# Audio tower on eight cores: transfers split at multiples of 16 rows, later weights and tables, an earlier read of the deciding word, and a new order

## The edit

Loads and stores of 100 and 125 partitions are issued as two transfers, of 96 and 4 or of 112 and 13. `frames` becomes one tile, and the last four rows of clips 1 to 7 come in one transfer. The weights `wqk` and `bqk` go to ScalarE's queue. The tables of the integer part (`lut`, `steps`, `b1`, `b2`) leave ScalarE's queue and come from SyncE's, after the frames and ahead of `w2_i`. The mask comes ahead of the frames of clips 2 to 7. The word `rest_steps` is read into a register before the last waits on SyncE, TensorE and VectorE, and the last 13 rows of the last block are stored from ScalarE. All places are new; five fillers are added. The diff, with those place tuples that concern the front and the transfers:

```diff
+FRAMES_EVEN = FRAME // 16 * 16
+TB_EVEN = TB // 16 * 16
-PE_SPECTRUM = (0, 4, 8, 10, 13, 15, 18, 23)
+PE_SPECTRUM = (1, 4, 8, 11, 14, 17, 22, 27)
-PE_MEL = (3, 6, 12, 14, 21, 26, 29, 32)
+PE_MEL = (3, 7, 13, 19, 25, 28, 31, 33)
-PE_EMBED = (5, 9, 17, 20, 27, 30, 33, 35)
+PE_EMBED = (5, 10, 16, 23, 30, 34, 37, 39)
-PE_MEL_OUT = 1
+PE_MEL_OUT = 0
-PE_QKV = 7
+PE_QKV = 6
-PE_BASE = 37
+PE_BASE = 41
-PE_TURN = (11, 28, 40, 59, 89, 149, 219, 267)
+PE_TURN = (9, 24, 38, 50, 95, 137, 201, 254)
...
-FILL_AT = (23, 36, 36, 36, 36, 390, 390, 392, 395, 395, 395, 395, 396, 396, 396, 396, 396, 399, 399,
-    399, 402, 402, 402, 402)
+FILL_AT = (4, 4, 20, 38, 38, 38, 39, 40, 40, 391, 396, 396, 396, 396, 396, 398, 398, 398, 398, 398,
+    398, 398, 398, 399, 399, 402, 402, 402, 402)
-ACT_LOOKUP = 0
-ACT_TABLES = 32
+ACT_TABLES = 34
...
-DVE_OWN = 3
+DVE_OWN = 2
-DVE_KEYS = (4, 5, 7, 13, 18, 22)
+DVE_KEYS = (3, 5, 6, 7, 8, 9)
-DVE_MEL_TURNED = 2
+DVE_MEL_TURNED = 4
-DVE_QKV = 9
+DVE_QKV = 11
-DVE_LOOKUP = (8, 12, 14, 17, 19, 21, 23, 25)
+DVE_LOOKUP = (15, 18, 19, 20, 21, 23, 25, 27)
-DVE_BASE = 29
+DVE_BASE = 30
-DVE_STATS = (6, 11, 15, 16, 24, 26, 27, 28)
+DVE_STATS = (10, 13, 14, 17, 22, 24, 28, 29)
-DVE_NORM = (10, 20, 30, 43, 53, 87, 126, 152)
+DVE_NORM = (12, 16, 26, 35, 59, 81, 118, 146)
...
-SP_FIRST = (3, 8, 10, 18, 20, 29, 35, 41)
+SP_FIRST = (4, 6, 11, 18, 23, 30, 36, 42)
-SP_REST = (4, 9, 11, 19, 23, 30, 36, 42)
+SP_REST = (5, 10, 12, 20, 25, 31, 37, 44)
-SP_LOAD = (5, 6, 7, 12, 13, 14, 15, 16, 17, 21, 22, 24, 26, 27, 28, 31, 32, 33, 37, 38, 39, 43, 44,
-    45)
+SP_LOAD = (7, 8, 9, 13, 14, 15, 16, 17, 19, 21, 22, 24, 26, 27, 29, 33, 34, 35, 38, 39, 41, 45, 46,
+    47)
-SP_RESULT = (25, 34, 40, 46, 47, 48, 49, 50)
+SP_RESULT = (28, 32, 40, 43, 48, 49, 50, 51)
-SP_WEIGHTS = (0, 1, 2)
+SP_WEIGHTS = (0, 1, 2, 3)
-SP_END = 51
+SP_END = 52
...
-        STORES = ROWS + 1
+        STORES = 2 * (ROWS + 1)
         hidden = [(score_ps, 0, 0), (score_ps, 0, NT), (score_ps, 1, 0), (score_ps, 1, NT),
                   (logits_ps, 0, 0), (logits_ps, 1, 0)]
-        def if_more_steps(eng, rest_pass, last_wait=None):
-
-            more = eng.value_load(rest_steps[0:1, 0:1], min_val=0, max_val=1)
+        def load_more_steps(eng):
+
+            return eng.value_load(rest_steps[0:1, 0:1], min_val=0, max_val=1)
+
+        def if_more_steps(eng, more, rest_pass, last_wait=None):
+
             with eng.If(more > 0):
                 for s in range(REST_PASSES):
                     rest_pass(s)
 
-                sp.dma_start(frames[r][:], a["frames"][r]).then_inc(frames_in[r], 16)
+                even = slice(0, FRAMES_EVEN)
+                sp.dma_start(frames[even, r, :], a["frames"][r, even]).then_inc(frames_in[r], 16)
+
+            def load_frames_rest(first, last, done):
+
+                rest = slice(FRAMES_EVEN, FRAME)
+                sp.dma_start(frames[rest, first:last, :],
+                             a["frames"][first:last, rest].rearrange("r p n -> p r n")
+                             ).then_inc(done, 16)
 
             load_frames(0)
+            load_frames_rest(0, 1, frames_in[0])
             sp.wait_ge(weights_padded, 1)
             bring(mel_t[:, 0:MELS], "mel_t", mel_in)
             load_frames(1)
-            bring(wqk[:], "wqk", wqk_in)
-            bring(bqk_in[:], "bqk", wqk_in)
+            load_frames_rest(1, ROWS, frames_rest_in)
             bring(wv[:], "wv_t", wv_in)
-            for r in range(2, 4):
+            for rows in (slice(0, TB_EVEN), slice(TB_EVEN, TB)):
+                sp.dma_start(later_keys_f[rows, :], a["later_keys_t"][rows]).then_inc(causal_in, 16)
+            for r in range(2, ROWS):
                 load_frames(r)
-            bring(later_keys_f[:], "later_keys_t", causal_in)
-            for r in range(4, ROWS):
-                load_frames(r)
 
             def bring_weights(stage):
 
                 if stage == 0:
+                    for dst, src in ((lut_i[:], a["lut"].to_broadcast([128, CODES])),
+                                     (steps[:], a["steps"]), (b1_i[:], a["b1"]),
+                                     (b2[0:TB_EVEN], a["b2"].to_broadcast([TB_EVEN, D])),
+                                     (b2[TB_EVEN:TB], a["b2"].to_broadcast([TB - TB_EVEN, D]))):
+                        sp.dma_start(dst, src).then_inc(lookup_in, 16)
+                elif stage == 1:
                     bring(w2_i[:], "w2_t", w2_in)
-                elif stage == 1:
+                elif stage == 2:
                     bring(w1_i[:], "w1_t", w1_in)
                 else:
@@ -536,14 +556,18 @@
             def store(r):
 
                 if r == LAST:
+                    more_steps.append(load_more_steps(sp))
                     sp.wait_ge(result_half, 1)
-                    sp.dma_start(out[r, 0], result[:, r, 0]).then_inc(result_out, 16)
+                    for rows in (slice(0, TB_EVEN), slice(TB_EVEN, TB)):
+                        sp.dma_start(out[r, 0, rows], result[rows, r, 0]).then_inc(result_out, 16)
                     sp.wait_ge(result_ready, ROWS)
-                    sp.dma_start(out[r, 1], result[:, r, 1]).then_inc(result_out, 16)
+                    sp.dma_start(out[r, 1, 0:TB_EVEN], result[0:TB_EVEN, r, 1]
+                                 ).then_inc(result_out, 16)
                 else:
                     sp.wait_ge(result_ready, r + 1)
-                    sp.dma_start(out[r].rearrange("b p f -> p b f"), result[:, r]
-                                 ).then_inc(result_out, 16)
+                    for rows in (slice(0, TB_EVEN), slice(TB_EVEN, TB)):
+                        sp.dma_start(out[r, :, rows].rearrange("b p f -> p b f"), result[rows, r]
+                                     ).then_inc(result_out, 16)
 
             for t in range(SP_END):
                 for stage in due(SP_WEIGHTS, t):
@@ -564,7 +588,7 @@
                     sp.dma_start(out[r].rearrange("b p f -> p b f"), result[:, r]
                                  ).then_inc(rest_out, 16)
 
-            if_more_steps(sp, rest_pass, (rest_out, 16 * ROWS))
+            if_more_steps(sp, more_steps[0], rest_pass, (rest_out, 16 * ROWS))
 
 
         @block.tensor
-                pe.wait_ge(frames_in[r], 16)
                 if r == 0:
+                    pe.wait_ge(frames_in[r], 32)
                     pe.wait_ge(fourier_in, 16)
                 else:
+                    pe.wait_ge(frames_in[r], 16)
+                    pe.wait_ge(frames_rest_in, 16)
                     pe.wait_ge(power_ready, r)
-                mm(logits_ps[0:2 * BINS, 0, 0:NT], fourier[:], frames[r][:],
+                mm(logits_ps[0:2 * BINS, 0, 0:NT], fourier[:], frames[:, r, :],
                    start=True, stop=True).then_inc(spectrum_done, 1)
 
             def mel(r):
 
+            more_steps = []
+
             def codes_turn(r):
 
+                if r == LAST:
+                    more_steps.append(load_more_steps(pe))
                 pe.wait_ge(codes_ready, r + 1)
                 if r and r != LAST:
-                    elif s:
-                        pe.wait_ge(rest_result, s)
+                    else:
+                        pe.wait_ge(*((rest_result, s) if s else (result_ready, ROWS)))
                     for c in range(2):
                         last = mm(back_ps[:, 0, 0:REST_ROWS * NT], w1[:, c, j * 128:(j + 1) * 128],
                                   codes_t[:, c, rows, :].rearrange("p r n -> p (r n)"),
-            if_more_steps(pe, rest_pass)
+            if_more_steps(pe, more_steps[0], rest_pass)
 
 
         @block.scalar
         def _(act):
-                for dst, src in ((lut_i[:], a["lut"].to_broadcast([128, CODES])),
-                                 (steps[:], a["steps"]), (b1_i[:], a["b1"]),
-                                 (b2[:], a["b2"].to_broadcast([TB, D]))):
-                    act.dma_start(dst, src).then_inc(lookup_in, 16)
 
             act.dma_start(fourier[:], a["fourier"]).then_inc(fourier_in, 16)
             act.dma_start(embed_w[:], a["embed_w"]).then_inc(embed_in, 16)
             act.dma_start(ident[:], a["identity"]).then_inc(ident_in, 16)
+            act.dma_start(wqk[:], a["wqk"]).then_inc(wqk_in, 16)
+            act.dma_start(bqk_in[:], a["bqk"]).then_inc(wqk_in, 16)
             act.preload_act_table_set("natural_log")
             act.wait_ge(pool_consts, 1)
 
@@ -1080,8 +1104,6 @@
                 last.then_inc(above_act, 1)
 
             for t in range(ACT_END):
-                if t == ACT_LOOKUP:
-                    load_lookup()
                 if t == ACT_TABLES:
                     act.preload_act_table_set("exp_and_others")
                 for r in due(ACT_POWER, t):
                     signs(r, 2)
+            act.wait_ge(result_ready, ROWS)
+            act.dma_start(out[LAST, 1, TB_EVEN:TB], result[TB_EVEN:TB, LAST, 1]
+                          ).then_inc(result_out, 16)
 
 
-                pool.wait_ge(causal_in, 16)
```

(129 more changed lines are left out.)

## The program it belongs to

```python
# x: (64, 40000); 250 frames of 100 samples, hop 160; D = 192, 12 heads of 16
power = abs(rfft(frames * window)) ** 2                # 51 bins
out = log(power @ mel.T + 1e-6) @ dct.T @ w_proj + b_proj      # hid
h = h + attention(layernorm(h))      # causal, softmax over 250 frames, @ wo.T
q = clip(round(layernorm(h) / 0.02), -128, 127)        # integer codes
acc1 = q @ W1.T + b1                                   # F = 768
g_in = clip(round(acc1 * M1) - 10, -128, 127)
g_out = gelu_lut[g_in + 128]                           # 64 codes, by table
h = h + ((g_out + 120) @ W2.T) * 1e-4 + b2
```

## Baseline

| | |
|---|---|
| median of 3 runs | 203.69 us (203.27 to 203.96) |
| the profiled execution's own time | 203.09 us |
| its span on the slowest core (core 0) | 201.2 us; the others 199.6 to 200.5 us |
| TensorE matmul busy | 182.6 us, 91% |
| VectorE busy | 124.1 us, 62% |
| ScalarE busy | 128.8 us, 64% |
| GpSimd busy | 79.4 us, 39% |
| chain that ended last: TensorE, ScalarE, VectorE | 47%, 14%, 11% |
| chain: the load of an integer weight `w_i<-in_w_t` | 6% |

### Its profile

How to read it: one execution, slowest core, us unless ns; L and a number is a source line. 1 busy time by engine, 2 the same in 40 slices (tenths; PEclk the granted TensorE clock), 3 DMA queues, 4 the chain that set the end, 5 groups by cost and what they waited for, 6 DMA issues and landing times.

```text
span 201.2 us, 4676 instructions; the slowest of 8 cores (199.6 to 201.2 us)
## 1 busy us (share of the span) xinstructions
PE 182.6 (91%) x1597; PEld 141.6 (70%) x1597; DVE 124.1 (62%) x349; ACT 128.8 (64%) x282; POOL 79.4 (39%) x212
## 2 busy tenths in 40 slices
PE   6999888699789999999999999999999999989770
PEld 2647565588458977878887887778879879766450
DVE  7432879966109685465877665847468767625630
ACT  3213699537894888776858967879776676661220
POOL 5130592967234591124742155425513313301310
PEclk9999999958999999999999999999999999999996
DMA  5862033773666758452144311453346201001011
GB/s 116 192 187 106 3 77 82 185 197 76 141 185 183 179 116 204 101 167 65 40 129 128 101 41 39 119 158 112 86 95 176 69 3 30 12 0 41 0 41 42
DMA packets 15728, 20.25 MB, mean 101 GB/s; under 512 B 3295, under 2 KB 15383, under 8 KB 15703
## 3 DMA queue, kind: packets, MB, share of 16 engines
q1 hardware_dynamic: 14859, 19.62, 37.6%
q10 hardware_dynamic: 844, 0.32, 0.7%
HBM read 12.24 MB, written 7.68 MB: 99 GB/s over the span
## 4 chain that ended last, share of the span: by engine, by line
PE 47%; ACT 14%; DVE 11%; issue 8%; POOL 8%; DMA 6%; SPq 3%; POOLq 0%; ACTq 0%; DVEq 0%
DMA w_i<-in_w_t 6%; PE back_ps L811 6%; ACT queries L1039 5%; PE logits_ps L738 5%; PE score_ps L697 4%; PE back_ps L845 4%; PE score_ps L704 4%; PE back_ps L856 4%; PE logits_ps L740 3%; ACT probs L1050 3%; PE front_ps L677 3%; PE mix_ps L769 2%; PE mix_ps L783 2%; PE score_ps L699 2%; SPq L471 2%
## 5 line engine op out<-in xcount | busy, mean ns | idle before, releaser
L1382 DVE TENSOR_REDUCE peak<-score_ps 125x3 f32<-125x375 f32 x96 | 50.5, 543 | 23.5 <-PE score_ps L704 21.5
L1050 ACT ACTIVATE probs<-logits_ps 125x375 f32<-125x375 f32 x96 | 42.6, 487 | 8.4 <-PE logits_ps L742 7.7
L738 PE MATMUL logits_ps<-later_keys_t,ident_b 125*125 125x250 bf16 x96 | 27.5, 287 | 3.5 <-ACT probs L1050 1.7
L697 PE MATMUL score_ps<-keys,queries 96*125 96x250 bf16 x96 | 27.7, 289 | 0.0
L1039 ACT COPY queries<-logits_ps 12x1000 bf16<-12x1000 bf16 x24 | 23.6, 985 | 6.2 <-PE logits_ps L718 5.2
L704 PE MATMUL score_ps<-ident_b,later_keys_t 125*125 125x250 bf16 x96 | 27.4, 285 | 0.0
L740 PE MATMUL logits_ps<-queries,keys 108*125 108x250 bf16 x96 | 26.1, 272 | 0.0
L699 PE MATMUL score_ps<-keys,queries 96*125 96x125 bf16 x96 | 21.6, 225 | 0.0
L738 PEld LDWEIGHTS logits_ps<-later_keys_t,ident_b 125*125 125x125 bf16 x96 | 12.9, 135 | 12.0 <-ACT queries L1039 6.2
L742 PE MATMUL logits_ps<-queries,keys 108*125 108x125 bf16 x96 | 20.9, 218 | 0.0
L1160 POOL TENSOR_TENSOR left<-whole,parts 128x250 f32<-128x250 f32 x24 | 15.6, 653 | 11.2 <-ACT parts L1018 11.1
(11 more groups left out here) (160 smaller groups left out, 393.8 us busy)
## 6 DMA issues: line engine op xcount, KB each, us to landing
parts_kept<-parts SPq DMA_DIRECT2D x32, 187.5 KB, 4.0
queries<-parts_kept SPq DMA_DIRECT2D x48, 93.8 KB, 2.2
keys<-parts_kept SPq DMA_DIRECT2D x24, 125.0 KB, 2.6
keys<-parts_kept SPq DMA_DIRECT2D x24, 62.5 KB, 2.4
out<-result SPq DMA_DIRECT2D x7, 187.5 KB
w_i<-in_w_t SPq DMA_DIRECT2D x2, 576.0 KB, 13.0
frames<-in_frames SPq DMA_DIRECT2D x8, 97.7 KB
wqk<-in_wqk SPq DMA_DIRECT2D x1, 288.0 KB, 3.3
```

What stands on the lines that cost most here:

```text
L697: mm(bank[:, TB:TRI], q_rows[:, TB:NT], k_rows, start=True, stop=False, skip_group_check=True)
L738: mm(bank[:, 0:NT], ident_b[0:TB, 0:TB], later_keys_t[:], start=True, stop=False, skip_group_check=True)
L1050: nc.scalar.activation(probs[G % 2][:, j, :], logits_ps[0:TB, m % 2, 0:TRI], ACT.Exp, scale=HD ** -0.5).then_inc(exp_done, 1)
L1382: v.tensor_reduce(peak[G % 2][:, j, :], score_ps[0:TB, n % 2, 0:TRI].rearrange("p (s k) -> p s k", k=TB), AX, ALU.max).then_inc(max_ready, 1)
```

## Measured

The edit saved 1.5% of the run time.

The kernel after takes 200.44 us (median of 4 runs, 199.97 to 201.27) against 203.5 us (4 runs, 203.27 to 203.96) of the kernel before: ratio 0.9851, 95% interval 0.981 to 0.9892, so 3.1 us less. Ratios here leave out executions in which one die ran over 1% longer than the other at a lower clock, so a ratio can differ a little from the quotient of two medians.

A forecast was written before the change was run, and what follows sets the result against it. Bounds: in the front VectorE's fixed order, waiting before the cast of w2; in the middle a nearly full TensorE. Sum: 203.7 - 3.5 + 0.5 - 1.2 - 1.0 = 198.5 us, range 195.8 to 202.2 us.

The forecast's parts named there:

- The copy and the first scaling go ahead of the cast of w2, so the first projection can start about 4.8 us earlier: Front: VectorE idles 7.31 us before casting w2 while the setup product's copy waits; moving it ahead starts the projection 4.8 us earlier.
- Of that, 3.5 us reach the end: Front: the lookup chain keeps part of the 4.8 us back, so 3.5 us are taken off the total.
- w2 itself comes no sooner: Front: more transfers now precede w2, so it lands no earlier; hence only 3.5 us of gain counted.
- In the middle nothing can be won, 0.5 us may be lost: Middle: TensorE is busy 38.80 of 40 us at full clock; the newly laid out order may cost 0.5 us.
- The split of the last stores saves 1.2 us: End: 125 rows seem to use 5 of 16 DMA engines; 112 rows over all take 0.8 instead of 2 us.
- Reading the word early saves 1 us: End: taking SyncE's read of the word off the 3.2 us after the last transfer saves about 1 us.
- The forecast's way to the other side: Front gains nothing as transfers delay w2 and tables; middle TensorE gaps cost 4 per cent; about 206 us, slower with 0.07.

## Afterwards

### Why the prediction was right in its direction and short in its size

The main cause of the outcome: the change makes a core about 7 us shorter, but only where TensorE's clock rises at about 11 us, and in every execution 3 to 5 of the 8 cores are late ones. The slowest core is the time. The early cores end at 192.4 to 193.7 us, the late ones at 197.2 to 199.5 us, the cores before at 199.6 to 201.2 us in the profiled execution. On the late cores of the profiled execution the clock rose at 18 to 20 us only and fell once more between 40 and 60 us. The late rise alone is enough: with SyncE's read put back behind its wait, one core rose at 18.4 us, kept its clock up to 60 us, and ended at 197.4 us, where five early ones ended at 193.5 to 194.3 us.

Two runs show that the fillers at the start move the rise. Without the change's own two early ones no core of ten executions ended under 194.8 us, and the ratio was 0.9893 (0.9857 to 0.9929). With 13 more at the start, which put the clock up by 8 us on every core, all eight cores had their first maxima at 37.3 to 38.9 us. The ratio was then 0.9756 (0.9667 to 0.9845), from two executions, against 0.9851 (0.981 to 0.9892) of the change as it is, so that this gives time back as well is likely and not shown.

The Trainium skill, "TensorE: Matmul & The Clock Gate", section "What's actually happening", has part of the picture: the throttled clock is the default and activity releases it, at a point that varies by about 0.5 us either way with where in the monitor's cycle the first matmul falls. Here the rise varied by 8 us between cores that were alike to 0.01 us until 10.5 us (cores 0 and 4), far more than that, and the measurement decides. Why one core rises at 11 us and another at 19 us stays open.

Forecast were 198.5 us (195.8 to 202.2 us) and a gain of 5.2 us; measured were 200.44 us and 3.1 us.

- **The copy and the first scaling go ahead of the cast of w2, so the first projection can start about 4.8 us earlier**: right for the copy, wrong for the projection on the cores that count. The copy came at 13.0 to 15.6 us instead of 19.6 to 21.1 us, and the first scaling about 3 us earlier on late cores and 6 us on early ones. The first projection came 1.9 us earlier on late core 0 (19.25 for 21.13 us) and 5.9 us earlier on early core 4. With the cast alone put back ahead of the copy the ratio was 0.9974: this place is the largest part of the gain, some 2.5 us. In its profiled execution that kernel lost time on the two cores whose clock had risen early: they ran dry, fell to half clock and ended last, while its late cores ended at 197.4 to 198.2 us, no later than with the change.
- **Of that, 3.5 us reach the end**: the step that failed. On the late cores, which set the time, the first maxima came at 41.0 to 42.1 us, no sooner than before (40.7 to 42.5 us); on the early ones at 37.4 to 38.5 us, the 3.5 us of the forecast. VectorE's idle time was taken for the limit of the front, and TensorE's own work there was left out of the sum. On core 0 TensorE was busy 4.00 us of every 4 us from 4 to 20 us, before and after, at its lower level: 1.04 us for a pair of matmuls that takes 0.59 us at the higher one. A copy that comes sooner only changes the order of that work. In addition eight projections stand ahead of the first scores in the new order, against six. The share of these two, the low clock and the added projections, is read from the rows; no run parts them.
- **w2 itself comes no sooner**: wrong. With the cast put back ahead of the copy VectorE waits for w2 and so shows its landing: 15.8 to 18.2 us, where it had been 18.9 to 20.5 us, although it is issued behind more transfers. Which of the changes to the transfers did that is open.
- **In the middle nothing can be won, 0.5 us may be lost**: about right. TensorE is as full as before. From the first maxima to the last results it is 150.7 to 150.8 us on early cores, 1.0 us less than the best core before (151.7 us), and 151.7 to 153.4 us on late ones, as before (151.7 to 153.9 us).
- **The split of the last stores saves 1.2 us**: failed. 125 rows did use only some of the engines: the strip showed 3 tenths, and the Trainium skill, "DMA: Bandwidth & Descriptors", section "Why a DMA increments its semaphore by 16 and not by 1", says that the number of engines is the largest up to 16 that divides the rows, which is 5 for 125. The strip agrees (5/16 is 0.31), and goes to 9 tenths after. But the stores landed 3.8 us after the last results as before, with SyncE spending 1.3 to 1.8 us on the two issues of the first half, where the one issue for it had taken 0.27 us. No run puts these stores back alone, so this is read from the rows of the two kernels.
- **Reading the word early saves 1 us**: the end of the span is 1.45 us shorter (mean of the cores). With SyncE's read alone put back, 0.7 us returned; the other 0.75 us is time behind the landing that went together with SyncE's wait for TensorE's queue (0.8 to 1.4 us before, 0.2 us after). That it is the work of the early reads on the other engines is likely; no run isolates it.
- On the slowest core of each profile this adds up: first maxima 0.6 us later, middle 0.5 us less, end 1.8 us less, together 1.7 us, which is 201.2 less 199.5. The profiled execution of the kernel after is the longest of its four (201.27 us against a median of 200.44), so the two profiled executions differ by 1.8 us where the medians differ by 3.1; the rest lies in executions of which there is no trace.
- The forecast's way to the other side, TensorE losing time in the middle of the new order, is there in kind: low-clock stretches between 40 and 60 us. They were there on four cores of the kernel before too. Its price was put at about 206 us; its own terms (203.7 us, 4 per cent of 150 us more, 2.2 us less at the end) give 207.5 us.

What stays open: why a late core loses its clock between 40 and 60 us in one execution and not in another. With 13 fillers laid there besides the 13 at the start, three of eight cores still lost it at 40 to 44 us, and the time was 199.04 us, ratio 0.9803. What the place of the cast was worth (2.5 us) and what the end gained (1.45 us) add up to more than the 3.1 us measured; with the uncertainty of the ratios that is no contradiction.

### What to carry to other kernels

When the metric is the slowest of eight cores, look at every core's span before anything else: two groups of spans under one program mean that something besides its order decides, and the gain that the fast group shows is not yet had. Before an idle engine's wait is priced, look whether the engine that it feeds has other work to do meanwhile. An early clock and a free order pay together: with early fillers alone the kernel before stayed at 1.0021, since TensorE then ran dry and the clock fell again, and with the order but a late clock the first maxima came no sooner than before. A transfer that is spread over more engines must also pay for its second issue; here the stores landed no sooner for it.

### What the runs showed of the hardware

- Without the early fillers TensorE did fp32 matmuls one after another from 3.8 to over 18 us on every core, busy 3.6 to 4.0 us of every 4, and stayed at the lower level (1.04 us for a pair of 250 columns); with two bf16 fillers of 512 columns at 7.42 us four of eight cores rose at 11 to 13 us. In that first stretch the recorded granted clock says 1.00 at either level.
- In the kernel before, with five bf16 fillers at the start and none in the 10 us after, one core was at the higher level at 5.6 us (0.66 us for a pair), stood 0.73 us for frames just before 7 us, and was back at the lower level at 8.2 us (1.12 us).
- After a stretch in which TensorE was busy 0.41 us of 4 us, the next 4 us were granted 0.52 of the clock though it was busy throughout.
- The issue of a store on SyncE took 0.27 to 0.31 us for 125 rows. In the kernel after, the two issues for 112 and 13 rows together took 1.3 to 1.8 us, the last one, of 112 rows, 0.32 to 0.65 us, and that of 13 rows on ScalarE 0.34 us.
- A register read of one word behind the last wait cost SyncE 0.7 us, the mean of eight cores in one execution.
